# Moving a fused kernel's set-up work into earlier phases, and routed-expert matmuls from fp32 to split fp32r

### What does this kernel compute?

```python
h = tok(x)                     # 8-bit quantised patches, 16x16 conv -> 25 tokens
h = concat([h, txt], axis=1)   # (16, 153, 192)
h = h + spiking_attention(layernorm(h))
# soft mixture: 32 experts x 32 slots, hidden 768
xn = l2norm(x); phin = scale * l2norm(phi, axis=0)
logits = einsum('bld,des->bles', xn, phin)
d_w = softmax(logits, -1); c_w = softmax(logits over all e*s)
eo = gelu(slots @ w1 + b1) @ w2 + b2
h = h + einsum('bkd,blk->bld', eo, c_w)
# layer 1: linear attention with a decay per head and a gate per token and head
gate = clip(sigmoid(sem_amp*ctx_amp*cos(sem_phase-ctx_phase)*temperature)*1.2-0.1, .05, .95)
h = h + decay_attention(layernorm(h)); h = h + swiglu(rmsnorm(h))
# routed mixture: 8 experts, top 2, hidden 384, and one shared expert
out = sum_e comb[:, e] * (silu(xf @ Wg[e].T) * (xf @ Wu[e].T)) @ Wd[e].T + shared(xf)
```

### Which lines change?

Phi's norms, the spiking thresholds and the folded attention weights are made in patches and during spiking attention. The images are loaded with whole rows of 84 pixels, on two queues, and quantised by channel. The decay phase's constants are loaded and folded in combine, and the gates are made there, a pair of batches in every second turn (the last pair in decay attention). The shared expert's weights are turned at the start of the mixture. A routed expert's gate and up matrices are copied by DMA into a layout of 128 rows with the last 64 input rows held twice, and are split into fp32r high and low parts by ScalarE and VectorE between the blocks of the shared expert. A tile's up step is then 5 fp32r matmuls for each matrix instead of 2 in fp32. The rows scattered back are ordered so that each partition's four pairs are contiguous, and the gathers and stores of 102 partitions are cut into 96 and 6.

```diff
 def patches(...)
-            for c in range(3):
-                for py in range(5):
-                    sp.dma_start(img[py:B * 5:5, c, :, :],
-                                 t["x"][:, c, PATCH * py:PATCH * py + PATCH, 0:80]).then_inc(s["img_in"], 16)
+        def load_img(eng, c, pys):
+            for py in pys:
+                eng.dma_start(img[py:B * 5:5, c, :, :].rearrange("p i w -> p (i w)"),
+                              t["x"][:, c, PATCH * py:PATCH * py + PATCH, :].rearrange("b i w -> b (i w)")).then_inc(img_in[c], 16)
+            for n, p in enumerate(t["attn_params"]):
+                pool.dma_start(prm_c[:, n, :], ...).then_inc(s["spk_in"], 16)
+            nc.gpsimd.tensor_tensor(sq[:, :, :], phi[:, :, :], phi[:, :, :], ALU.mult).then_inc(s["sq_ready"], 1)
+            nc.gpsimd.tensor_tensor(wrow[:, :, :], wrow[:, :, :], inv_c... , ALU.mult).then_inc(s["wrow_ready"], 1)
...
 def spiking_attention(...)
+            nc.gpsimd.tensor_tensor(phi[:, :, :], phi[:, :, :], phi_norm[:, :].unsqueeze(1).to_broadcast([128, 2, SLOTS]),
+                                    ALU.mult).then_inc(s["phi_scaled"], 1)
...
+            nc.scalar.copy(phins[:, 0:3:2, :], phi[:, :, :]).then_inc(s["phi_hi"], 1)
...
 def dispatch(...)
-            nc.vector.tensor_tensor(sq, phin[:, :, :], phin[:, :, :], ALU.mult).then_inc(s["sq_ready"], 1)
-            dve.wait_ge(s["norm_ps"], 1)
...
-            nc.vector.tensor_copy(phins[:, 0:3:2, :], phin[:, :, :]).then_inc(s["phin_hi"], 1)
...
-            pe.wait_ge(s["phin_ready"], 2)
...
 def combine(...)
+            for q in range(4):
+                pool.dma_start(tc.wproj[lo:lo + DH, :, :], ...).then_inc(s["proj_in"], 16)
...
+                if isinstance(b, int) and b == 0:
+                    fold()
...
+                gates = u and not (isinstance(k, int) and k == 0)
+                if gates:
+                    gch.base, gch.n = SETUP + (k - 1) * ALL, 0
+                    dve.wait_ge(s["th_ready"], b - 1)
+                    gate_arguments(nc, gch, tc, th, k - 1, s["arg_ready"], k)
                 dve.wait_ge(s["lth_ready"], b + 1)
...
+                if gates:
+                    dve.wait_ge(s["arg_th"], k)
+                    gate_results(nc, gch, tc, vgate, k - 1, s["gate_ready"], k)
...
             def copy_gu(e, n):
                 act.wait_ge(s["wt_ps"], 3 * e + n + 2)
-                nc.scalar.copy(wguT[:, bass.ds(e, 1), n, :, :]..., psum[0:DC, 6:8, 0:F1]).then_inc(s["wt_out"], 1)
+                act.wait_ge(kept[n], 48 * e)
+                nc.scalar.copy(stage_T[:, n, 0, :], psum[:, 6, 0:F1])
+                nc.scalar.copy(stage_T[0:64, n, 1, :], psum[0:64, 7, 0:F1]).then_inc(s["wt_out"], 1)
+                act.wait_ge(s["wt_out"], 3 * e + n + 2)
+                act.dma_start(wgu[:, bass.ds(e, 1), n, 0, :]..., stage_T[:, n, 0, :]).then_inc(kept[n], 16)
+                for half in range(2):
+                    act.dma_start(wgu[64 * half:64 * half + 64, bass.ds(e, 1), n, 1, :]...,
+                                  stage_T[0:64, n, 1, :]).then_inc(kept[n], 16)
...
 def gate_arguments / gate_results (new, the formulas of gates() for 2 batches: 128x48 instead of 128x384)
...
 def decay_attention(...)
-            gates_load(sp)
-            for dst, src in (... 9 loads ...): sp.dma_start(dst, src).then_inc(s["consts_in"], 16)
-            for n, wn in enumerate((t["attn_qn_w"], t["attn_kn_w"])): ... 6 loads
-            for r in range(4): ... wproj;  for g in range(NHG): for r in range(4): ... memn
...
-            pe.wait_ge(s["consts_in"], CONSTS * 16)
-            pe.wait_ge(s["wproj_ready"], 1)
...
 def routed_mixture(...)
+            def rests_of(e):
+                dve.wait_ge(s["w_hi"], e + 1)
+                nc.vector.tensor_tensor(wlo[:, e, :, :], wgu[:, e, :, 0, :].bitcast(FP32), hi[:, :, 0, :], ALU.subtract)
+                nc.vector.tensor_tensor(wgu[64:128, e, :, 1, :], ..., hi[64:128, :, 1, :],
+                                        ALU.subtract).then_inc(s["w_lo"], 1)
...
+            def round_off(e):
+                nc.scalar.copy(rounded[e % 2], wgu[:, e, :, :, :].bitcast(FP32)).then_inc(s["w_hi"], 1)
+            def round_in_place(e):
+                nc.scalar.copy(wgu[:, e, :, 0, :], wgu[:, e, :, 0, :].bitcast(FP32))
+                nc.scalar.copy(wgu[0:64, e, :, 1, :], ...).then_inc(s["w_ready"], 1)
...
             def up(i):
-                pe.wait_ge(s["xsT_ready"], i + 1)
+                pe.wait_ge(s["xsT_hi"], i + 1)
...
+                parts = ((0, 0, high), (0, 0, low), (1, 0, both), (0, 1, high), (1, 1, both))
                 for a, of in ((0, s["gate_ps"]), (1, s["up_ps"])):
-                    for c in range(2):
-                        mm = nc.tensor.matmul(psum[:, 2 * u + a, 0:F1], xsT[:, u, c, :],
-                                              wguT[:, bass.ds(e, 1), a, c, :]..., start=(c == 0), stop=(c == 1))
+                    for n, (c, xp, wp) in enumerate(parts):
+                        if a == 0 and n == 3:
+                            pe.wait_ge(s["xsT_ready"], i + 1)
+                        mm = nc.tensor.matmul(psum[:, 2 * u + a, 0:F1], xsT[:, u, xp, c, :],
+                                              wp[:, :, a, :]..., start=(n == 0), stop=(n == len(parts) - 1))
                     mm.then_inc(of, 1)
...
+            def rest(i):
+                dve.wait_ge(s["xsT_hi"], i + 1)
+                nc.vector.tensor_tensor(xsT[:, i % 2, 1, :, :], psum[:, 4, 0:256]..., xsT[:, i % 2, 0, :, :].bitcast(FP32),
+                                        ALU.subtract).then_inc(s["xsT_ready"], 1)
...
-        pairs_v = pairs_d.rearrange("(k p a) d -> p k a d", p=TM, a=2)
+        pairs_v = pairs_d.rearrange("(p k a) d -> p k a d", p=TM, a=2)
+        parts = ((0, 96), (96, TM))
...
-                sp.dma_start(pairs[k], pairs_v[:, PER * k:PER * k + PER, :, :]).then_inc(pair_in[k], 16)
+                for lo, hi in parts:
+                    sp.dma_start(pairs[k][lo:hi], pairs_v[lo:hi, PER * k:PER * k + PER, :, :]).then_inc(pair_in[k], 16)
```

More of the change, by code:

```diff
@@ L3 @@
 from contextlib import ExitStack
+from dataclasses import dataclass
 FP32 = mybir.dt.float32
@@ L91, in row_bc, with prepared, sb, patches @@
     return ap.unsqueeze(0).to_broadcast([parts] + list(ap.shape))
-def patches(nc, t, psum):
+@dataclass
+class Prepared:
+    ident: object
+    ones: object
+    heads_mask: object
+    thr_c: object
+    thr_d: object
+    wrow: object
+    phi: object
+    norm: object
+    phins: object
+def prepared(nc, ctx, room):
+    def sb(name, shape, dt=FP32):
+        return ctx.enter_context(nc.sbuf_tensor("pre_" + name, shape, dt))
+    return Prepared(ident=sb("ident", [128, 128]), ones=sb("ones", [128, 128]), heads_mask=sb("heads_mask", [DC, DC]),
+                    thr_c=sb("thr_c", [DC, 8]), thr_d=sb("thr_d", [DC, 6, DC]),
+                    wrow=room[0:DC, 0:8 * D].rearrange("p (k d) -> p k d", k=8), phi=sb("phi", [128, 2, SLOTS]),
+                    norm=sb("norm", [128, NG]), phins=sb("phins", [128, 3, SLOTS], F32R))
+def patches(nc, t, psum, pre, room):
     KC = KPATCH // 128
+    IMGW = 84
     with ExitStack() as ctx:
@@ L114, in patches @@
         emb = sb("emb", [100, 4, D])
[L115 to L116 removed]
+        prm_c = sb("prm_c", [DC, 5, 8])
+        inv_c = sb("inv_c", [DC, 8])
+        scale = sb("scale", [128, 1])
+        ident, ones, phi, norm, wrow, thr_d = pre.ident, pre.ones, pre.phi, pre.norm, pre.wrow, pre.thr_d
+        s = phase_sems(ctx, nc, "tok", "consts_in bias_in img_in0 img_in1 img_in2 txt_copied img_q w_q identb_ready turned evacuated "
+                       "product scaled stored chain spk_in phi_in ones_ready wrow_in var_ready root inv_ready wrow_ready "
+                       "sq_ready norm_ps norm2 norm_root")
@@ L187, in _ @@
                 mm.then_inc(s["product"], 1)
+            pe.wait_ge(s["ones_ready"], 1)
+            pe.wait_ge(s["sq_ready"], 1)
+            for g in range(NG):
+                for c in range(2):
+                    rows = D_ROWS[c]
+                    mm = nc.tensor.matmul(psum[:, 7, g:g + 1], sq[0:rows, c, 128 * g:128 * g + 128], ones[0:rows, 0:1],
+                                          start=(c == 0), stop=(c == 1))
+            mm.then_inc(s["norm_ps"], 1)
         @block.scalar
         def _(act):
+            load_img(act, 0, range(5))
+            load_img(act, 2, range(2, 5))
             for k in range(KC):
@@ L685, in _ @@
         def _(sp):
[L686 to L689, removed]
-                sp.dma_start(phin[64 * half:64 * half + 64, 1, :], phi[128:D, :]).then_inc(s["consts_in"], 16)
-            sp.dma_start(scale[:, :], row_bc(t["ffn_scale"], 128)).then_inc(s["consts_in"], 16)
             def load_turned(T):
@@ L862, in _ @@
         def _(pe):
-            pe.wait_ge(s["ones_ready"], 1)
-            pe.wait_ge(s["sq_ready"], 1)
-            for k in range(2):
-                for c in range(2):
```

(79 more changed lines are left out.)

560 lines of the change are left out of this document (285 added, 275 removed).

### What does the profiler show before the change?

The page is one execution under the profiler, slowest core; times in us unless marked ns, Lnnn a source line. Parts: engine busy times, 40 slices in busy tenths (PEclk is TensorE's granted clock), DMA queues, the critical chain, the costliest instruction groups (busy, mean ns, idle before and its releaser), DMA issues. The chain is left out here.

```text
span 2063.8 us, 26962 instructions
## 1 busy us (share of the span) xinstructions
PE 1726.0 (84%) x8490; PEld 1310.1 (63%) x8490; DVE 867.2 (42%) x1878; ACT 623.1 (30%) x1061; POOL 355.8 (17%) x534
## 2 busy tenths in 40 slices
PE   2994599996999999996888289999999857899990
PEld 2552334335999999996787257777777754666660
DVE  3573755532323232220333566766666335222222
ACT  1010244434444444440122234443434111122220
POOL 0110111110111111111100122222112004522220
PEclk9895789987999999998998668888987858999995
DMA  4122344424343434334885600000000001111113
GB/s 107 51 76 68 35 55 66 70 48 118 118 142 111 145 110 144 116 123 120 236 264 155 166 8 20 24 23 23 19 15 26 8 6 32 50 38 42 45 35 110
DMA packets 218059, 163.50 MB, mean 79 GB/s; under 512 B 52543, under 2 KB 205259, under 8 KB 217952
## 3 DMA queue, kind: packets, MB, share of 16 engines
q1 hardware_dynamic: 195004, 131.54, 25.2%
q0 software_dynamic: 11424, 20.23, 3.0%
q10 hardware_dynamic: 11556, 10.78, 1.6%
HBM read 112.92 MB, written 50.00 MB: 79 GB/s over the span
## 5 line engine op out<-in xcount | busy, mean ns | idle before, releaser
L1088 PE MATMUL banks<-exp_w,exp_hT 128*128 128x192 f32 x1536 | 254.6, 326 | 0.0
L1088 PEld LDWEIGHTS banks<-exp_w,exp_hT 128*128 128x128 f32 x1536 | 251.1, 190 | 2.4
L1076 PE MATMUL banks<-exp_sls,exp_w1s 128*128 128x512 f32 x960 | 232.1, 400 | 14.3 <-DVE exp_sls L1039 14.3
L1076 PEld LDWEIGHTS banks<-exp_sls,exp_w1s 128*128 128x128 f32 x960 | 182.7, 191 | 51.6 <-issue 15.0
L1025 ACT ACTIVATE exp_hT<-banks,exp_b1T 128x512 f32<-128x512 f32 x192 | 132.1, 688 | 260.9 <-PE banks L1076 260.9
L1035 DVE TENSOR_TENSOR exp_w1s<-exp_w,exp_w1s 128x768 fp32r<-128x768 f32 x32 | 30.7, 958 | 290.3 <-ACT exp_w1s L1015 290.3
L1001 POOL DMA_DIRECT2D eo_dram<-exp_eo x128 | 70.7, 553 | 434.8 <-DVE exp_eo L1049 424.2
L2704 PE MATMUL banks<-ff_wguT,moe_xsT 96*128 x368 | 132.7, 504 | 14.2 <-ACT moe_xsT L2593 14.0
L1301 PE MATMUL banks<-cmb_eo,cmb_cw 128*128 128x192 f32 x512 | 98.0, 343 | 19.0 <-DMA cmb_h<-h_dram 19.0
L2704 PEld LDWEIGHTS banks<-ff_wguT,moe_xsT 96*128 96x128 f32 x368 | 67.1, 192 | 62.6 <-issue 26.8
L2193 PE MATMUL banks<-dec_xrT,dec_w 96*128 96x153 f32 x512 | 96.6, 342 | 3.8 <-DVE dec_hid L1875 3.3
(11 more groups left out here) (381 smaller groups left out, 2893.8 us busy)
## 6 DMA issues: line engine op xcount, KB each, us to landing
exp_w<-in_L_ffn_w_dram SPq DMA_DIRECT2D x32, 576.0 KB, 4.3
exp_w<-in_L_ffn_w_dram SPq DMA_DIRECT2D x32, 384.0 KB, 6.1
exp_w<-in_L_ffn_w_dram SPq DMA_DIRECT2D x64, 192.0 KB, 6.7
eo_dram<-exp_eo POOLq DMA_DIRECT2D x128, 96.0 KB
cmb_eo<-eo_dram SPq DMA_DIRECT2D x16, 768.0 KB, 6.5
cmb_cw<-cwT_dram SPq DMA_DIRECT2D x16, 612.0 KB, 5.1
cwT_dram<-dsp_cwT SPq DMA_DIRECT2D x16, 512.0 KB, 5.0
cwT_dram<-dec_blank SPq DMA_DIRECT2D x1, 4508.0 KB, 20.0
```

The lines of the kernel that those rows point to most:

```text
L1076: mm = nc.tensor.matmul(psum[:, j, :], w1s[:, wp, 128 * j:128 * j + 128], sls[:, xp, c, :], start=(n == 0), stop=(n == len(parts) - 1))
L1088: mm = nc.tensor.matmul(psum[:, 6 + n, a * D:a * D + D], hT[:, u, j, at:at + 128], w2[:, u, j, :], start=(j == 0), stop=(j == HJ - 1))
```

### What were the times without the change?

| what | before |
|---|---|
| median of 3 executions | 2065.55 us (2057.69 to 2066.79) |
| profiled execution | 2065.66 us, its span 2063.8 us |
| TensorE matmul / weight load busy | 1726.0 us (84%) / 1310.1 us (63%) |
| VectorE, ScalarE, GpSimd busy | 867.2, 623.1, 355.8 us |
| DMA | 163.50 MB, mean 79 GB/s |
| mean granted TensorE clock | 0.883 |

### What did the forecast say?

TensorE was taken to bound the long phases and stand idle at the joints; 7 + 10 + 24 + 19 + 42 + 12 - 10 = 104 us saved gave about 1960 us, between 1928 and 1990.

### Faster or slower?

The edit saved 3.9% of the run time.

| what | before | after |
|---|---|---|
| median, 4 runs each | 2063.86 us (2057.69 to 2066.79) | 1982.83 us (1979.54 to 1985.47) |
| ratio, 95% interval | | 0.961 [0.9581, 0.964] |
| profiled execution, its span | 2065.66, 2063.8 us | 1985.47, 1983.7 us |
| mean granted TensorE clock | 0.883 | 0.885 |
| DMA | 163.50 MB | 171.73 MB |

What follows compares the result with a forecast made beforehand.

Steps and rivals of the forecast that it cites:

- Dispatch's start, 27 us: Start of dispatch: logits need no longer wait for phi's last split, own tokens ready by 195 us, so 27 us go.
- Decay attention's start, 19 us: Start of decay attention: TensorE's 23.4 us wait for constants shrinks to inputs and last gates, so 19 us go.
- The tiles, 42 us: Mixture's up step: ten fp32r matmuls at about 0.18 us replace 2.84 us; 46 tiles give 42 us.
- The allowance of 0.1 us a tile for the remainders: Mixture's tiles: remainders VectorE must make before the fourth matmul cost perhaps 0.1 of the 1.0 us saved per tile.
- The splits of the weights: Mixture, before the tiles: splitting the weights fits beside the scatter.
- The gather, 12 us: Mixture's end: the final gather of 26.23 us becomes contiguous and spreads better, 12 us less.
- Patches and spiking attention, 7 and 10 us less 3: Earlier image quantisation saves 7 us, earlier spiking attention turns about 10; phi's splits at its tail cost 3.
- Combine, 10 us: Combine pays 10 us for 6 MB of detour and transfers issued ahead of the tanh; gates fit VectorE's waits.
- The strongest way to end slower: Combine's 16 turns cost 96 us, tiles stay at 4.67 us, first tile 15 us later: about 2073 us; slower, chance 0.02.

### Why was the prediction right in its sum and wrong on combine?

The kernel was forecast at 1960 us and takes 1982.83: faster, as forecast, but by 81 us and not by 104. The main cause of the gain is work taken out of TensorE's way at four places: dispatch's first logits come 4.7 us after its start instead of 34.4, decay attention starts its matmuls 1.8 us after the barrier instead of 21.5, a tile of the mixture takes 3.84 us instead of 4.67, and the end after the last scatter takes 29.0 us instead of 45.5. These four give 100 us (29.7 + 19.7 + 34.5 + 16.5), the last two shown by runs: with fp32 matmuls of equal row number put back the kernel took 2016.64 us, so fp32r is worth 33.8 us, and with the transfers of 102 partitions uncut the end took 44.6 us. The first two were read from the traces only, not tried by a run. Combine takes 41 us of it back.

Point by point:

- *Dispatch's start, 27 us.* It was 29.7: phi is ready, and the first tokens set the start. The rest of dispatch was 10.9 us shorter as well, which nobody had forecast; the same matmuls were busy 214.1 us instead of 221.4, at a granted clock of 0.93 instead of 0.90. All the kernels that had the change took 231 to 240 us for dispatch, the one before 276.9. Why the rest gained isn't settled.
- *Decay attention's start, 19 us.* It was 19.7. The whole phase was 24.1 us shorter; its length varies, 501.5 to 509.9 us in eight of nine executions with the change and 490.0 in one.
- *The tiles, 42 us.* They gave 34.5. The mechanism was right, the size too large: ten matmuls of 384 columns take 2.01 us and not 1.8, so a tile saves 0.83 us, 38 us in 46 tiles, and late loads of sorted rows take some 3.5 us of that. The allowance of 0.1 us a tile for the remainders was not needed: the up step's saving of 2.84 - 2.01 us is the tile's whole saving. The splits of the weights did fit beside the scatter: without them the first tile came 131.7 us after the phase's start, with them 132.7.
- *The gather, 12 us.* The gather itself fell from 26.23 to 17.28 us, by 9. The end as a whole gave 16.5, for the forecast left out that the stores spread better too. Its reason, contiguous rows, was the lesser one: the order alone gives 1 us, the cut into 96 and 6 the rest.
- *Patches and spiking attention, 7 and 10 us less 3.* They gave 5.9 together. The images came earlier (the patches' product by 4.1 us), but the norms of phi, moved into patches, end that phase now. Spiking attention's first turn starts 9 us earlier, but its own length varies: the code of the change took 147.9 to 161.6 us in nine executions, at a granted clock of 0.71 to 0.82. What it gained is not separable from that.
- *Combine, 10 us.* This step failed. The forecast put 10 us on the detour of the weights over DMA and held that the gates fit into VectorE's waits; combine took 41 us more. With the weights' detour left out it fell by 17 us, with the gates left out by 7, with both by 25.5, and the kernel to 1951.74 us. The forecast had the right place, the issue ahead of the tanh, but far too small a size. Its transfers stand in ScalarE's queue ahead of the tanh and made it 1.85 us late in six turns, 11 us together, and with the transfers issued by GpSimd the turns fell by 10.5 us where leaving the detour out took 13.6. The gates, 22 us of VectorE, stand ahead of the next turn's addition. The 13 us that are left with both out are 6.5 to the first addition and as much in the turns, mostly the first three. The first half are the constants that are loaded at the start: loaded later, the first addition came 5.8 us sooner, but the time was lost in a later turn and at the end. The other half wasn't isolated.

The strongest way to end slower was added up wrongly: 2065.55 less the 104 us, with combine at 96 us instead of 10, the tiles' 42 us lost and 15 us of delay, gives about 2105 us and not 2073.

The sum came near partly by luck. Combine cost 31 us more than forecast, patches with spiking attention gave 8 less and the tiles 7.5 less. Dispatch, decay attention, soft experts and the tail gave 24 us more than forecast, of which 10.9 in the rest of dispatch have no known cause; without these 24 the time would have been outside the range.

### What carries over to other kernels?

Work moved out of a joint is free only where the phase that takes it in has room for it: look at the place in the turn's chain where it will stand, on each engine and each queue. Here 1.7 us of issue in front of an operation that TensorE awaits cost 1.85 us in each of six turns, and 22 us of vector work ahead of the next addition cost a third of its length. In the turns the 6 MB beside it cost less than the issue did, 3 us against 10.5, each seen in one execution. Before a speed-up of tiles is multiplied by their number, look whether their loads can keep up.

### What did the runs show of the hardware that was not expected?

- In fp32, matmuls that alternate between 128 and 64 rows lose the overlap of their weight load: 174 waits of about 0.55 us, an up step of 3.43 us instead of 2.84 with 128 rows in both, at the same granted clock of 1.00. The Trainium skill, in "TensorE: Matmul & The Clock Gate", section "Step-by-step: what each phase is for", says that weight loads are pulled ahead of running matmuls when the row groups don't conflict or when the load goes to the background weights; no run here shows which of the two conditions fails when the number of rows changes.
- Transfers of 102 partitions keep the DMA engines at 3 to 4 tenths and about 140 GB/s; cut into 96 and 6, the same bytes run at 9 tenths and mostly 150 to 280 GB/s.
- Eight matmuls of combine took 1.60 us in one place, at a granted clock of 0.92, and 2.66 us in another of the same turn, at 0.56, less than 1 us after TensorE had stood idle for 1.27 us. The turns had longer waits and a granted clock of 0.90 instead of 0.98, with 14.4 us more of busy time for the same 791 matmuls. When detour and gates were left out, it came back to 0.94 only. That the waits lower the clock is argued from this, not shown by a run of its own.
- ScalarE did no other work while its queue issued transfers: three of them took 1.7 us, a fourth 0.55, and the tanh behind them was 1.85 us late. With the three issued by GpSimd no tanh was late.
